# Scores of an mLSTM cell by row tiles of 32 rows from the plain queries, new states in column tiles, PSUM dealt out anew

## The edit

The scores of a head are now one product of 32 rows, a row tile each, from plain keys and plain queries; four heads go to four banks of PSUM, and a chunk's two halves lie side by side in them, so that one group of eight products serves a chunk and there is no second buffer. `q_diag` and its building go; the factor 1/sqrt(32) moves into the copy of the queries, and `own` becomes ones. The new state of a head is a product of 32 columns, a column tile each. Gates have one bank in place of two, and the old and new states share one. TensorE's order is by chunk.

```diff
-        q_diag = sb("q_diag", [P, 2, 2, HH, S])
...
-        ps_s = [ctx.enter_context(nc.psum_tensor(f"c_s{i}", [P, HH * P], F32)) for i in range(2)]
-        ps_g = [ctx.enter_context(nc.psum_tensor(f"c_g{i}", [P, HH, P], F32)) for i in range(2)]
+        ps_s = ctx.enter_context(nc.psum_tensor("c_s", [P, HH, 512], F32))
+        ps_g = ctx.enter_context(nc.psum_tensor("c_g", [P, HH, P], F32))
         ps_in = ctx.enter_context(nc.psum_tensor("c_in", [P, 512], F32))
-        ps_old = ctx.enter_context(nc.psum_tensor("c_old", [P, 512], F32))
-        ps_new = ctx.enter_context(nc.psum_tensor("c_new", [P, 512], F32))
+        ps_state = ctx.enter_context(nc.psum_tensor("c_state", [P, 512], F32))
+        ps_old = ps_state[:, 0:NH * W]
+        ps_new = ps_state[:, NH * W:NH * W + 2 * W].rearrange("p (k w) -> p k w", w=W)
         ps_t = ctx.enter_context(nc.psum_tensor("c_t", [P, TB, P], F32))
...
-        LAID = NJ - 1 + 2
+        LAID = NJ - 1
...
             if first(t) and k:
-                return (ps_in, ps_old, ps_new)[k - 1][:].rearrange("p (t d) -> p t d", d=P)
-            return ps_t
-
-        def queries(t, k):
-
-            return (q_diag[:, t.slot, k], xT[:, t.slot, k, :].unsqueeze(1).broadcast_to([P, HH, S]),
-                    own[:, :, 0:1].broadcast_to([P, HH, S]))
+                return (ps_g, ps_state, ps_in)[k - 1][:] if k == 1 else (ps_state, ps_in)[k - 2][:].rearrange("p (t d) -> p t d", d=P)
+            return ps_t[:]
...
-                    if not first(t.plus(1)):
-                        lay_queries(t.plus(1), 0)
                 if t.plus(-1).inside():
                     root(t.plus(-1))
-                if t.plus(1).inside():
-                    lay_queries(t.plus(1), 1)
...
-                wait(act, scored, t.times(NU, -NU))
+                wait(act, scored, t.times(NJ, -NJ))
                 wait(act, olds, t.times(NJ - 1, 1 - NJ))
-                wait(act, laid, t.times(LAID, -LAID - 1))
-                nc.scalar.activation(xT[:, t.slot, k, :], turn_bank(t, k)[:].rearrange("p t d -> p (t d)"), ACT.Copy).then_inc(stored, 1)
+                nc.scalar.activation(xT[:, t.slot, k, :], turn_bank(t, k).rearrange("p t d -> p (t d)"), ACT.Copy,
+                                     scale=DH ** -0.5 if k < DC else 1.0).then_inc(stored, 1)
...
-                    last = nc.scalar.activation(gate_sb[:, u % 2, g, :], ps_g[u % 2][:, g, :], ACT.Exp,
+                    last = nc.scalar.activation(gate_sb[:, u % 2, g, :], ps_g[:, g, :], ACT.Exp,
...
-                    if 1 <= u <= 2 * DC and nxt.inside():
-                        store(nxt, u - 1)
+                    if u % 2 and nxt.inside():
+                        store(nxt, u // 2)
...
-            dve.wait_ge(stored, 1)
-            nc.vector.tensor_tensor(*queries(Tile(0, 0, 2, B), 0), ALU.mult).then_inc(laid_first, 1)
...
-                wait(dve, scored, t.times(NU, u + 1))
+                wait(dve, scored, t.times(NJ, u // 2 + 1))
                 wait(dve, gates_done, t.times(NU, u + 1))
                 wait(dve, inner, t.times(NU, u - 3))
-                nc.vector.tensor_tensor(pair[:, u % 4].rearrange("p g s -> p (g s)"), ps_s[u % 2][:],
-                                        gate_sb[:, u % 2].rearrange("p g s -> p (g s)"), ALU.mult).then_inc(paired, 1)
+                nc.vector.tensor_tensor(pair[:, u % 4], ps_s[:, :, u % 2 * P:(u % 2 + 1) * P], gate_sb[:, u % 2], ALU.mult).then_inc(paired, 1)
...
-                                        ps_new[:, 0:NH * W].rearrange("p (k g w) -> p k g w", k=2, w=W),
+                                        ps_new.unsqueeze(2).broadcast_to([P, 2, HH, W]),
...
-                        if u % 2 == 1 and u // 2 >= 1:
-                            take_old(t, u // 2)
...
+                    if t.inside() and u % 2 == 1 and u // 2 >= 1:
+                        take_old(t, u // 2)
...
-            def score(t, u):
+            def score(t, j):
+
+                cols = slice(j * P, (j + 1) * P)
+                if j == 0:
+                    wait(pe, stored, t.times(2 * DC, 2 * DC))
+                    wait(pe, laid, t.times(LAID, LAID))
+                    wait(pe, placed, t.times(2, 2))
+                wait(pe, paired, t.times(NU, 2 * j))
+                for k in range(2):
+                    for g in range(HH):
+                        rows = slice(g * DH, (g + 1) * DH)
+                        last = nc.tensor.matmul(ps_s[:, g, k * P:(k + 1) * P], xT[rows, t.slot, DC + k, cols], xT[rows, t.slot, k, cols],
+                                                start=True, stop=True, tile_position=(g * DH, 0))
+                last.then_inc(scored, 1)
+
+            def gate(t, u):
+
                 j, k = UNITS[u]
-                cols = slice(j * P, (j + 1) * P)
-                if u == 0:
-                    wait(pe, stored, t.times(2 * DC, 2 * DC))
-                    wait(pe, laid, t.times(LAID, LAID - 1))
-                    if first(t):
-                        pe.wait_ge(laid_first, 1)
-                    wait(pe, placed, t.times(2, 2))
-                wait(pe, paired, t.times(NU, u - 1))
-                nc.tensor.matmul(ps_s[u % 2][:], xT[:, t.slot, DC + k, cols], q_diag[:, t.slot, k, :, cols],
-                                 start=True, stop=True).then_inc(scored, 1)
-
-            def gate(t, u):
-
-                j, k = UNITS[u]
-                wait(pe, gates_done, t.times(NU, u - 1))
-                o = ps_g[u % 2]
+                wait(pe, gates_done, t.times(NU, u))
+                o = ps_g
...
             def new_state(t, j):
                 wait(pe, states, t.times(NS_, STATE_AT[j - 1][0] if j else STATE_AT[-1][0] - NS_))
+                wait(pe, olds_in, t.times(NJ - 1, max(0, j - 1)))
                 for k in range(2):
-                    last = nc.tensor.matmul(ps_new[:, k * HH * W:(k + 1) * HH * W], keys[:, t.slot, j, k * P:(k + 1) * P],
-                                            vals[:, t.slot, j, HH * k:HH * (k + 1), :].rearrange("p h w -> p (h w)"), start=True, stop=True)
+                    for g in range(HH):
+                        h = HH * k + g
+                        last = nc.tensor.matmul(ps_new[g * DH:(g + 1) * DH, k, :], keys[:, t.slot, j, h * DH:(h + 1) * DH],
+                                                vals[:, t.slot, j, h, :], start=True, stop=True, tile_position=(0, g * DH))
                 last.then_inc(news, 1)
...
+                wait(pe, states, t.times(NS_, STATE_AT[j][0] if j < NJ - 1 else STATE_AT[j - 1][1]))
...
-                for u in range(NU):
+                before, nxt = t.plus(-1), t.plus(1)
+                for j in range(NJ):
                     if t.inside():
-                        score(t, u)
-                        gate(t, u)
-                        if u % 2 == 0 and u // 2 < NJ - 1:
-                            new_state(t, u // 2)
-                        if u % 2 == 1 and u // 2 >= 1:
-                            old_state(t, u // 2)
-                    if u >= LAG:
-                        if t.inside():
-                            inner_values(t, u - LAG)
-                    elif t.plus(-1).inside():
-                        inner_values(t.plus(-1), u - LAG + NU)
-                    if u < 2 * DC and t.plus(1).inside():
-                        turn(t.plus(1), u)
+                        score(t, j)
+                        gate(t, 2 * j)
+                    if nxt.inside():
+                        turn(nxt, j)
+                    if j and t.inside():
+                        inner_values(t, 2 * j - 2)
+                    elif not j and before.inside():
+                        inner_values(before, NU - 2)
+                    if t.inside() and j < NJ - 1:
+                        new_state(t, j)
+                    if t.inside():
+                        gate(t, 2 * j + 1)
+                    if j and t.inside():
+                        inner_values(t, 2 * j - 1)
+                        old_state(t, j)
+                    elif not j and before.inside():
+                        inner_values(before, NU - 1)
```

More of the change, by code:

```diff
@@ L1484, in mlstm @@
         power = sb("power", [P, NJ])
-        ps_s = [ctx.enter_context(nc.psum_tensor(f"c_s{i}", [P, HH * P], F32)) for i in range(2)]
-        ps_g = [ctx.enter_context(nc.psum_tensor(f"c_g{i}", [P, HH, P], F32)) for i in range(2)]
+        ps_s = ctx.enter_context(nc.psum_tensor("c_s", [P, HH, 512], F32))
+        ps_g = ctx.enter_context(nc.psum_tensor("c_g", [P, HH, P], F32))
         ps_in = ctx.enter_context(nc.psum_tensor("c_in", [P, 512], F32))
-        ps_old = ctx.enter_context(nc.psum_tensor("c_old", [P, 512], F32))
-        ps_new = ctx.enter_context(nc.psum_tensor("c_new", [P, 512], F32))
+        ps_state = ctx.enter_context(nc.psum_tensor("c_state", [P, 512], F32))
+        ps_old = ps_state[:, 0:NH * W]
+        ps_new = ps_state[:, NH * W:NH * W + 2 * W].rearrange("p (k w) -> p k w", w=W)
```

(7 more changed lines are left out.)

## What the kernel has to compute

```python
qk = jnp.einsum('hsd,htd->hst', qh, kh) / np.sqrt(DH)
C = qk * D_mat                       # D_mat: exp of the gates, causal
normalizer = jnp.maximum(jnp.abs(C.sum(axis=-1, keepdims=True)), jnp.exp(-max_log_D))
h = jnp.einsum('hst,htd->hsd', C / (normalizer + EPS), vh)
h = h.transpose(1, 0, 2).reshape(Slen, D)
mu = h.mean(axis=-1, keepdims=True)
var = h.var(axis=-1, keepdims=True)
return (h - mu) / jnp.sqrt(var + LN_EPS) * ln_scale
```

## Where the time went without the edit

| what | value |
|---|---|
| time, median of 3 runs | 1087.37 us (1083.07 to 1087.55) |
| the profiled execution | 1085.91 us, span 1084.2 us, mean granted clock 0.916 |
| busy share of the span: PE, DVE, ACT, POOL | 77%, 75%, 61%, 39% |
| first score of the cell, last score | 708.7 us, 922.4 us |
| `vals` of the next tile laid out (ACT, L1585), second and eighth tile | 723.90 us, 884.47 us |
| pair, DVE L1644, 128x512 | x64, mean 685 ns |
| last stored queries end, first score starts | 705.25 us, 708.7 us |
| ScalarE's gates, L1602, idle before them | 62.0 us, of it 61.7 us until TensorE's gates |

### Profiler output for the unedited kernel

The page is one execution under the profiler, slowest core; times in us unless marked ns, Lnnn a source line. Parts: engine busy times, 40 slices in busy tenths (PEclk is TensorE's granted clock), DMA queues, the critical chain, the costliest instruction groups (busy, mean ns, idle before and its releaser), DMA issues. The chain is left out here.

```text
span 1084.2 us, 19771 instructions
## 1 busy us (share of the span) xinstructions
PE 838.7 (77%) x6089; PEld 495.4 (46%) x6110; DVE 813.8 (75%) x1506; ACT 657.4 (61%) x1208; POOL 417.9 (39%) x383
## 2 busy tenths in 40 slices
PE   0069999999999984589899869489999997257566
PEld 0025545554554542345555534366666675222233
DVE  4666777777777788368878764738978888869896
ACT  3227787877778764466565354666555557268680
POOL 2644756666576310145445310153333330000056
PEclk9999999999999998699999989589988988579876
DMA  9326343433434300000000020000000000000013
GB/s 313 94 50 161 79 102 85 88 90 82 94 78 104 91 7 1 0 1 2 0 0 1 1 87 7 2 1 2 1 2 0 0 1 1 1 0 0 1 48 108
DMA packets 103493, 48.41 MB, mean 45 GB/s; under 512 B 75384, under 2 KB 98552, under 8 KB 103432
## 3 DMA queue, kind: packets, MB, share of 16 engines
q1 hardware_dynamic: 37384, 43.46, 14.0%
q10 hardware_dynamic: 66048, 4.20, 3.8%
HBM read 34.26 MB, written 12.58 MB: 43 GB/s over the span
## 5 line engine op out<-in xcount | busy, mean ns | idle before, releaser
L573 ACT ACTIVATE probs<-ps_exp,tile_scale 128x512 f32<-128x512 f32 x320 | 210.9, 679 | 82.8 <-PE ps_exp L635 77.7
L380 DVE TENSOR_REDUCE rowmax<-ps_max 128x2 f32<-128x256 f32 (+3 forms) x256 | 201.6, 810 | 27.8 <-PE ps_max L619 27.0
L618 PE MATMUL ps_max<-ks,qs 66*128 66x384 f16 (+3 forms) x512 | 132.6, 314 | 70.8 <-DMA qs<-zeros 38.4
L634 PE MATMUL ps_exp<-qs,ks 66*128 66x384 f16 (+3 forms) x512 | 135.1, 307 | 16.6 <-ACT probs L573 15.8
L1082 POOL TENSOR_TENSOR square<-relu 128x512 f32<-128x512 f32 x64 | 77.0, 1207 | 98.6 <-ACT relu L1050 93.6
L1602 ACT ACTIVATE gate_sb<-c_g,a_t 128x128 f32<-128x128 f32 x256 | 72.9, 369 | 62.0 <-PE c_g L1796 61.7
L619 PE MATMUL ps_max<-mask_qk,ident 128*128 128x128 bf16 x512 | 105.5, 228 | 0.0
L618 PEld LDWEIGHTS ps_max<-ks,qs 66*128 66x128 f16 x512 | 51.1, 101 | 105.5 <-DVE rowmax L380 43.3
L635 PE MATMUL ps_exp<-mask_kq,ident 128*128 128x128 bf16 x512 | 97.3, 222 | 0.0
L634 PEld LDWEIGHTS ps_exp<-qs,ks 66*128 66x128 f16 x512 | 50.4, 98 | 99.0 <-issue 41.0
L648 PE MATMUL ps_out<-probs,vs 128*32 128x512 f32 (+3 forms) x1024 | 89.7, 445 | 3.2 <-ACT probs L573 1.7
(11 more groups left out here) (340 smaller groups left out, 1957.9 us busy)
## 6 DMA issues: line engine op xcount, KB each, us to landing
scratch<-parts SPq DMA_DIRECT2D x128, 64.0 KB, 2.2
qs<-scratch SPq DMA_DIRECT2D x64, 128.0 KB
ks<-scratch SPq DMA_DIRECT2D x64, 128.0 KB
c_sb<-in_ctx SPq DMA_DIRECT2D x8, 512.0 KB, 8.9
x_sb<-in_x SPq DMA_DIRECT2D x8, 512.0 KB, 8.8
vs<-in_ctx ACTq DMA_DIRECT2D x32, 128.0 KB, 3.3
out<-x_sb SPq DMA_DIRECT2D x8, 512.0 KB, 2.9
qs<-maxparts SPq DMA_DIRECT2D x64, 4.0 KB, 1.7
```

The costliest lines, as they stand in the source:

```text
L380: nc.vector.tensor_reduce(rowmax[:, t.slot2, :].rearrange("p (g i) -> p g i", i=QB)[:, 2 * h:2 * h + 2, i], ps_max[n % 2][:, :, 0:P * (i + ...
L573: nc.scalar.activation(probs[:, prob_slot(t, e), :], ps_exp[e % 2][:], ACT.Exp, scale=tile_scale[:, t.slot:t.slot + 1]).then_inc(exp_done, 1)
L618: nc.tensor.matmul(o, qs[:, t.slot, g, P * i:P * (i + 1)], ks[:, t.slot, g, 0:P * (i + 1)], start=True, stop=False)
L634: nc.tensor.matmul(o, ks[:, t.slot, g, P * j:P * (j + 1)], qs[:, t.slot, g, P * j:POS], start=True, stop=False)
```

## Measured

Slower: a run takes 2.1% more time than it did.

| | before | changed |
|---|---|---|
| time, median | 1087.16 us (1083.07 to 1087.55, 4 runs) | 1108.29 us (1105.42 to 1111.16, 4 runs) |
| the profiled execution | 1085.91 us, span 1084.2 us | 1107.87 us, span 1106.1 us |
| mean granted clock | 0.916 | 0.864 |
| first score, last score of the cell | 708.7 us, 922.4 us | 706.0 us, 942.4 us |
| a tile (`vals` of the second to the eighth tile, over six) | 26.8 us | (904.02 - 724.82) / 6 = 29.9 us |

The kernel is slower by 21 us: the ratio is 1.0209, 95% interval 1.0174 to 1.0244. The difference lies in the cell. The first score comes 2.7 us earlier and the last one 20 us later; from the last score to the end of the span it is 161.8 us before and 163.7 us in the changed kernel. Here is the granted clock of both kernels in 40 equal slices, first before, then changed. The cell begins in the 27th slice.

The account below looks back on a forecast made before the run. TensorE was taken to bound the mLSTM cell. Tiles of 25.6 us against 26.8 save 9 us over eight, plus 4 to 5 us of prologue, giving 1073 us, range 1050 to 1094.

Parts of the forecast that it names:

- The block of VectorE by GpSimd, and TensorE's half clock after it, go: mLSTM cell, each tile: without block-diagonal queries, about 2.7 us of blocked VectorE and up to 4 us of half clock vanish.
- Four to five us of prologue: Before the cell's first score: the two first query builds go, saving 4 to 5 us once.
- Row tiles run side by side, 0.9 us for a chunk's scores; new states 0.4 us more: Cell, per two units: four row tiles overlap, scores 0.9 us in place of 1.7; eight narrow state products add perhaps 0.4 us.
- The 0.2 us for changes of tile shape: Cell, TensorE, per two units: changing tile shape was claimed to add 0.2 us.
- 0.9 us idle before each group, 6.4 us a chunk: Cell, TensorE: single score buffer makes a 2.6 us wait with 1.7 us of work, 0.9 us idle; two units total 6.4 us.
- the sum: Cell, per two units: scores, the rest, new states, tile-shape changes and idle time add to 6.4 us, 25.6 us a tile.
- All products at full clock, so a tile takes 25.6 us against 26.8 us: Cell: a tile takes 25.6 us against 26.8, saving 9 us over eight tiles.
- The prediction's case for a slower kernel: Cell: row tiles don't overlap and repeated gaps bring half clock back, 28.5 us a tile, 1097 us; chance of slower 0.17.
- The comparison with 26.8 us: Cell: the forecast tile of 25.6 us was set against the old kernel's 26.8 us a tile, block-diagonal queries included.

## Review

### Why the prediction was wrong

The main cause of the 21 us: scores are now made for a whole chunk into a single buffer, in an order of TensorE by chunks. Ahead of most score groups TensorE must wait until ScalarE has the second gates of the chunk and VectorE has multiplied them with the scores ("weighed" them). Three kernels show the parts, the first two with plain queries read over all 128 rows, so that their scores are sums over four heads. Dropping the block-diagonal queries alone gave 1058.5 us from 1086.3 us: -28 us. With the order by chunks on top, the two score products of a chunk waiting for both weighed halves and one gate bank, but all products as they were, the kernel took 1117.9 us: +59 us. From there to the changed kernel, 1108.3 us, it is -10 us; this step holds the row and column tiles and also the bank shared by old and new states. Together that is the measured +21 us, in this order of the steps. TensorE's idle time ahead of the scores was 5.7, 45.4 and 26.0 us in the three. So of the 50 us between the first and the changed kernel, 20 us are this idle time. The granted clock fell as well, from 0.97 to 0.67 in the middle of the cell (730 to 880 us), and with the wait filled by other products it was 0.98 and the changed kernel 32 us faster.

Point by point:

- **The block of VectorE by GpSimd, and TensorE's half clock after it, go:** right. VectorE's 128x4 product fell from 2857 to 434 ns. Alone this was worth 26.8 - 22.7 = 4.1 us a tile. The trace before has GpSimd building queries from 749.93 us for 3.61 us, while VectorE's product began at 750.62 us and took 2.94 us, so both ended at about 753.55 us. The Trainium skill ("SBUF — State Buffer", SBUF: two separate sides) says that VectorE, in an operation with two SBUF inputs, and a GpSimd operation that reads SBUF share a port pair under an exclusive lock: whichever starts first keeps it for its whole instruction and the other blocks fully. The trace agrees in these two rows.
- **Four to five us of prologue:** too much. The first score came 2.7 us earlier, and 0.8 us of this is that the cell itself began earlier in that execution (ScalarE's first norm at 697.98 in place of 698.80 us). TensorE's last wait ahead of the first score was 4.04 us, for the query builds, and is now 2.24 us, for ScalarE's copy of the last keys: this runs only at 705.39 us, behind two norms, since the copies are spread over every second unit.
- **Row tiles run side by side, 0.9 us for a chunk's scores; new states 0.4 us more:** the overlap was right, the sizes too high: 0.65 us for the scores, and new states 0.26 us in all. The Trainium skill ("TensorEngine Tiling (Array Packing)", Key Properties) says that different tiles can load weights and multiply in parallel; the trace agrees, with 0.65 us against 1.89 us when the same sixteen instructions ran over all 128 rows. The 0.2 us for changes of tile shape cannot be told apart in any row.
- **0.9 us idle before each group, 6.4 us a chunk:** the idle time was 1.05 to 2.12 us in a stretch at full clock, longer where pieces of the tail stood ahead of the weighing in VectorE's order (operations of 1.22 and 0.75 us, where TensorE waited 2.12 us). A chunk still took 5.8 us at full clock, less than the 6.4 us of the sum, as the products were shorter.
- **All products at full clock, so a tile takes 25.6 us against 26.8 us:** this is the step that failed. The sum priced the wait as idle time only and put its effect on the clock at nothing. The clock fell to 0.67 on average from 730 to 880 us (0.91 before), a chunk took 9.0 us at half clock, and a tile 29.9 us. The 4.3 us a tile above the sum make 34 us over eight tiles, of the 35 us between the predicted 1073 us and the measured 1108 us. The prediction's case for a slower kernel had the half clock come back, at 1097 us, but together with row tiles that don't overlap; they overlapped and it came all the same. With 1.1 us of products that nobody reads put into the wait, the changed kernel had a clock of 0.98, 25.2 us a tile and 1076.2 us. That this is close to the predicted 25.6 us and 1073 us is in part luck: too little idle time stood in the sum against products that were too long. And the wait alone does not bring the clock down: with scores over all 128 rows TensorE waited longer ahead of them and the clock was 0.94.
- **The comparison with 26.8 us:** it also hid what the wait costs with hardly any half clock. The right partner is the old order without block-diagonal queries, 22.7 us a tile at clock 0.97. Against it the new order with the old products took 30.6 us at 0.93, as TensorE idled 27.3 us in 150 in place of 4.8 us.

Open is how the row tiles enter into the clock. Ahead of the scores TensorE waits 1.19 us at full clock in both of two runs: with scores over 128 rows (1.89 us a group) the clock was 0.94, with row-tile scores computed twice (1.11 us a group) 0.72. The groups differ in length and in form, and no run held one of them fixed. Open too is how the 59 us divide between TensorE's order and the wait for both halves.

### What to carry to other kernels

A change that removes one thing and tightens another is to be priced in two steps: the removal alone, and then what the new order costs against that, not against the old kernel. Where fewer buffers make TensorE wait for a chain over ScalarE and VectorE at each chunk, count the wait both as idle time and as a risk for the clock. Faster products did not shorten that wait here: it was 1.19 us ahead of a group of 1.89 us and ahead of one of 1.11 us, so its share of the chunk grew. One buffer could go for nothing, the gates' second bank in the old order (1058.3 against 1058.5 us), while the order by chunks with a single turn of the scores cost 59 us. That the gates' chain was short enough to fit into a unit's work would explain it; this was not tested.

### What the runs showed of the hardware

- Products whose results nobody reads made the kernel faster: 1.1 us of them ahead of the wait in each chunk (in seven of the eight tiles) took the changed kernel from 1108.3 to 1076.2 us, with the granted clock at 0.98 in place of 0.67 from 730 to 880 us.
- TensorE was busy for 133.54 of 150 us in the changed kernel at a granted clock of 0.67, and for only 121.46 us at 0.94 with its scores over 128 rows: the busy share does not tell the clock, as the same products count longer at half clock (a score group 1.17 us in place of 0.65 us).
- Sixteen score instructions of 32 rows took 0.65 us at full clock and 1.17 us at half, against 1.89 us over 128 rows at full clock; about 2.9 times faster side by side. The Trainium skill ("TensorEngine Tiling (Array Packing)", Theoretical Speedup) has up to 4 times for a dimension of 32 or less.
